# A Mamba layer with an FP4 feed-forward: the diagonal conv taps are built one per weight group instead of one per two

## The edit

The diagonals of tile i are built behind group i (before: behind group 2i). Their store is issued behind the load of step i + 8 (before: 2i + 6). Building tile g still waits for the store of tile g - 2, whose buffer it takes.

```diff
@@ block.sync
-            if s >= 6 and s % 2 == 0 and s // 2 - 3 < ND:
-                i = s // 2 - 3
+            if s >= 8 and s - 8 < ND:
+                i = s - 8
                 sp.wait_ge(diag_set, KC * (i + 1))
                 sp.dma_start(tap_d[i], diag[i % 2][:, :, :]).then_inc(diag_stored[i % 2], 16)
@@ block.scalar
-            if g % 2 == 0 and g // 2 < ND:
-                i = g // 2
-                if i == 0:
+            if g < ND:
+                if g == 0:
                     act.wait_ge(taps_loaded, 16)
-                if i >= 2:
-                    act.wait_ge(diag_stored[i % 2], 16 * (i // 2))
+                if g >= 2:
+                    act.wait_ge(diag_stored[g % 2], 16 * (g // 2))
                 for k in range(KC):
-                    nc.scalar.activation(diag[i % 2][:, k, :], ident[:, :], ACT.Copy,
-                                         scale=taps[:, i, k:k + 1]).then_inc(diag_set, 1)
+                    nc.scalar.activation(diag[g % 2][:, k, :], ident[:, :], ACT.Copy,
+                                         scale=taps[:, g, k:k + 1]).then_inc(diag_set, 1)
```

## The computation

```python
def fp4_quant_dequant(x):
    xb = x.reshape(shape[:-1] + (shape[-1] // BLOCK, BLOCK))
    scale = jnp.maximum(jnp.max(jnp.abs(xb), axis=-1, keepdims=True) / 6.0, jnp.float32(1e-12))
    xn = xb / scale
    idx = jnp.searchsorted(_MID, jnp.abs(xn))
    return (_GRID[idx] * jnp.sign(xn) * scale).reshape(shape)
...
xc = lax.conv_general_dilated(x_branch.transpose(0, 2, 1), conv_w, window_strides=(1,),
                              padding=[(D_CONV - 1, 0)], feature_group_count=D_INNER, ...)
...
xn = _layernorm(x, axis=-1)
x = x + attn(xn, W_in, conv_w, conv_b, W_x, A_log, D_param, dt_bias, W_out) + ffn(xn, w_gate, w_up, w_down)
```

## The kernel as it stood

| what | value |
|---|---|
| median of 3 runs | 5503.01 us (5499.39 to 5504.99) |
| profiled execution | 5503.01 us, span 5501.1 us |
| PE busy | 4912.3 us (89%) |
| DVE (VectorE) busy | 4675.6 us (85%) |
| ACT (ScalarE) busy | 2864.2 us (52%) |
| POOL (GpSimd) busy | 3959.6 us (72%) |

### Its profile

One profiled execution on the slowest core, in us unless ns is written; L12 is line 12 of the kernel. 1 busy time (PEld: TensorE's weight loads), 2 busy tenths in 40 slices (PEclk: granted clock), 3 DMA queues, 4 the chain that ended last, 5 costly groups with the idle time before them and its releaser, 6 DMA issues.

```text
span 5501.1 us, 79462 instructions
## 1 busy us (share of the span) xinstructions
PE 4912.3 (89%) x22020; PEld 3237.7 (59%) x22020; DVE 4675.6 (85%) x5783; ACT 2864.2 (52%) x4719; POOL 3959.6 (72%) x2042
## 2 busy tenths in 40 slices
PE   2899999999999688989989989889898998998967
PEld 1788888888887245555545545445555554555544
DVE  9666666767675199999999999999999999999997
ACT  2111111111111467777677777677776777777755
POOL 5233333333332299999999999999999999999996
PEclk9999999999999899999999999999999999999979
DMA  2111111111110223232223323232323232332221
GB/s 79 39 42 42 42 42 42 42 42 42 42 42 31 94 78 99 87 113 88 92 91 110 93 82 104 95 97 89 99 87 114 88 94 89 110 93 87 89 84 65
DMA packets 292071, 423.42 MB, mean 77 GB/s; under 512 B 33873, under 2 KB 123985, under 8 KB 287585
## 3 DMA queue, kind: packets, MB, share of 16 engines
q1 hardware_dynamic: 291680, 419.02, 24.5%
HBM read 348.62 MB, written 70.29 MB: 76 GB/s over the span
## 4 chain that ended last, share of the span: by engine, by line
DVE 17%; PE 16%; issue 15%; POOL 10%; ACT 9%; DVEq 1%; DMA 0%; POOLq 0%; ACTq 0%; SPq 0%
DVE hs L1156 11%; POOL v L961 6%; DVE acc L1170 6%; PE mm L1218 5%; ACT decay L1122 4%; PE ht L1281 3%; PE mm L1227 3%; PE mm L1269 2%; POOL hw L971 2%; PE yw L1291 1%; PE mm L1235 1%; POOL dt L990 1%; DVEq L821 1%; ACT L1131 1%; POOL sz L986 1%
## 5 line engine op out<-in xcount | busy, mean ns | idle before, releaser
L961 POOL TENSOR_TENSOR v<-u,b_rep 128x1024 f32<-128x1024 f32 x1024 | 2403.4, 2362 | 151.0 <-DVE hs L1156 146.7
L1122 ACT ACTIVATE decay<-dt,a_neg 128x512 f32<-128x512 f32 x2048 | 1391.4, 687 | 735.8 <-DVE hs L1156 714.7
L1281 PEld LDWEIGHTS ht<-ident,hs 128*128 128x128 f32 x6400 | 784.4, 145 | 1191.4 <-issue 689.7
L1156 DVE TENSOR_TENSOR_SCAN hs<-decay,v 128x512 f32<-128x512 f32 x1024 | 1223.6, 1213 | 180.6 <-POOL v L961 116.5
L1156 DVE TENSOR_TENSOR_SCAN hs<-decay,carry,v 128x512 f32<-128x512 f32 x1024 | 1284.3, 1271 | 49.9 <-ACT decay L1122 35.9
L1281 PE MATMUL ht<-ident,hs 128*128 128x128 f32 x6400 | 1022.8, 284 | 308.7 <-DVE acc L1170 155.9
L1170 DVE SCALAR_TENSOR_TENSOR acc<-ht,c_now,acc 128x512 f32<-128x512 f32 x1600 | 1164.7, 728 | 18.6 <-PE ht L1281 17.5
L491 ACT ACTIVATE sg<-gate 128x512 f32<-128x512 f32 (+1 forms) x192 | 108.1, 563 | 1333.3 <-PE up L537 1333.3
L971 POOL TENSOR_TENSOR hw<-hs,c_rep 128x512 f32<-128x512 f32 x448 | 571.2, 1275 | 10.4 <-DVE hs L1156 10.4
L1218 PE MATMUL mm<-x_in,w_in 128*128 128x512 f32 x1024 | 543.8, 641 | 25.2 <-DMA x_in<-xnt_d 17.6
L1269 PE MATMUL mm<-w_out,yt 128*128 128x512 f32 x1024 | 506.9, 601 | 9.2 <-ACT xb L1029 5.7
(11 more groups left out here) (127 smaller groups left out, 7884.7 us busy)
## 6 DMA issues: line engine op xcount, KB each, us to landing
b_rep<-ssm_d SPq DMA_DIRECT2D x512, 256.0 KB, 3.4
tap_diag<-tap_d SPq DMA_DIRECT2D x128, 256.0 KB, 3.5
w_out<-in_L_attn_W_out SPq DMA_DIRECT2D x32, 1024.0 KB, 6.9
rtb<-res_d SPq DMA_DIRECT2D x128, 256.0 KB, 4.1
c_rep<-ssm_d SPq DMA_DIRECT2D x448, 64.0 KB, 3.3
xt<-in_L_attn_x SPq DMA_DIRECT2D x64, 256.0 KB, 2.8
xnt_d<-xntb SPq DMA_DIRECT2D x64, 256.0 KB, 2.7
rt<-in_L_attn_x SPq DMA_DIRECT2D x64, 256.0 KB, 2.6
```

The lines of the kernel that those rows point to most:

```text
L961: nc.gpsimd.tensor_tensor(v[k % 2][:, j:j + 2, :], u[g][:, j:j + 2, :], b_rep[k % 4][:, :].unsqueeze(1).broadcast_to([P, 2, CL]), ALU.mult ...
L1122: nc.scalar.activation(decay[n % 3][:, :], dt[g][:, j, :], ACT.Exp, scale=a_neg[:, GD * g + j, s:s + 1]).then_inc(decay_ready, 1)
L1156: nc.vector.tensor_tensor_scan(h[k % 2][:, j, :], decay[n % 3][:, :], v[k % 2][:, j, :], carry[:, s, GD * g + j:GD * g + j + 1] if c.secon ...
L1281: last = nc.tensor.transpose(ht[add_no[k, t] % 2][:, j, :], h[k % 2][:, j, t * P:(t + 1) * P], ident[:, :])
```

## A guess before measuring

VectorE, never idle in the weight phase, would stall behind late stores through ScalarE's copy: six waits of 6.8 us give 41 us, and 5503 + 41 = 5544 us, range 5534 to 5552.

## Measured

New time over old: 1.0060, so slower.

The changed kernel takes 5537.5 us (median of 4 runs, 5530.4 to 5541.1) against 5501.6 us before (4 runs): ratio 1.0060, 95% interval 1.0047 to 1.0073, so it is 35.9 us slower. Over all 14 runs on record of the changed kernel the median is 5534.2 us (5528.4 to 5541.1), 33.2 us above the median of 25 runs of the kernel before, 5501.1 us.

A forecast was written before the change was run, and what follows sets the result against it.

The forecast's parts named there:

- The pairing of waits: Weight phase: ScalarE at group g waits for store g - 2, so for normalisation g + 3; groups 2 to 7 wait, six times.
- the extra work on ScalarE fits its slack: Weight phase: 1.26 us of diagonals in every step, not every second, would fit ScalarE's slack in the 4.21 us step.
- the closed chain: Weight phase, subtraction to next subtraction through normalisation, load issue, store, diagonals, copy and handovers: 11.0 us instead of 4.2.
- the way from a subtraction to the next normalisation: Chain term in the weight phase, from VectorE's subtraction to the normalisation: 3.8 us.
- nothing is given back: After the stalls, VectorE has no idle time in the rest of the phase; the next starts behind a common end.
- the handovers: Chain term in the weight phase, beside diagonals 1.26 and copy 0.60: about 0.3 us.
- The other terms: Rest of the chain in the weight phase: normalisation 1.41 us, load issue 0.4, store 3.2.
- The first stall: VectorE's subtraction due at 25.42 us waits for group 2's copy until 32.2: 6.8 us.
- The way out that was weighed against it: ScalarE's idle time (2.45 us before a copy) and four turned banks swallow the waits, leaving 5503 us; same 0.04.

## Afterwards

### Why the prediction was right about the cause and 7 us too high in the size

**The main cause is shown.** Each store of a tile of diagonals was put so late that it depends on work that comes after the point at which ScalarE waits for its buffer. ScalarE's program is in order, so the next group's copy is held behind the diagonals, VectorE's subtraction behind the copy, and the next normalisation on GpSimd, which the next store waits for, behind VectorE. Six waits of VectorE, 37.5 us together less some 4 us that come back, are the loss; the weight phase ends at 178.2 us instead of 144.3. With the stores issued two load steps sooner and everything else as in the changed kernel, the phase ended at 144.1 us and the kernel took 5500.4 us, against 5501.1 us for the kernel before in the same comparison. With the diagonals built at the old pace and only the stores moved four load steps later, it ended at 178.4 us and took 5537.2 us. Lateness alone makes the loss, and the faster pace alone makes none.

**The pairing of waits was read correctly.** The prediction said that the diagonals behind group g wait for store g - 2, which is issued behind the normalisation of the rows of step g + 3, so that the wait repeats six times, for groups 2 to 7. The trace has exactly six, and 49.6 us of ScalarE's idle time before them ended with a store.

**That the extra work on ScalarE fits its slack was right.** 1.26 us of diagonals in every step beside a copy of 0.60 us fit a step of 4.21 us. With four buffers instead of two, the same doubled pace and the same late stores gave 5500.3 us, against 5501.1 us before.

**The sum was too high by 7 us, for two mis-sized terms.** The prediction added up one turn of the closed chain, from a subtraction of VectorE to the next one, to 11.0 us, 6.8 us more than a step before, and took that six times: 41 us. The phase grew by 34.0 us.

**The first term is the way from a subtraction to the next normalisation; "nothing is given back" was wrong with it.** The prediction took 3.8 us for it, as before. It measured 34.87 - 31.76 = 3.11 us. The difference is one instruction, the mask at line 116: 0.42 us after a stall, 1.10 us in an undisturbed step, where it starts while GpSimd is scaling back (line 151). In a stall GpSimd runs out of work, and VectorE finds it idle. Six times 0.68 us are 4.1 us of the 37.5 us given back, which leaves 33.4 us; the phase grew by 34.0 us. The reason given, that VectorE has no idle time in the rest of the phase, is not quite so either: it waits 3.1 us in the steps of w_down, in both kernels, and the delay did not use that up.

**The second term is the handovers, which were overestimated.** Diagonals, copy and handovers were put at 1.26 + 0.60 + 0.3 = 2.16 us, the 0.3 without a measured time behind it; from the start of the diagonals to the start of the subtraction the trace has 41.65 - 39.86 = 1.79 us. The copy starts at 41.04, 0.10 us before the diagonals end (39.86 + 1.28), and the subtraction 0.04 us after the copy. The other terms held: normalisation 1.41, load issue 0.40 against 0.4, store 3.18 against 3.2. So one turn of the chain took 3.11 + 1.41 + 0.40 + 3.18 + 1.79 = 9.89 us instead of the predicted 11.0, and 6 x (9.89 - 4.21) = 34.1 us instead of 41. The first stall was 6.2 us instead of 6.8. The predicted 5544 us stand against 5537.5 us measured, the predicted 41 us against 35.9. Part of that closeness is luck: the four runs lie about 2 us above what the phase explains, and the median over all 14 runs on record, 5534.2 us, is at the very bottom of the predicted range of 5534 to 5552 us.

**The way out that was weighed against it did not come.** The prediction weighed that ScalarE's idle time and the four PSUM banks of transposed tiles would swallow the waits. ScalarE's slack took only 49.6 - 37.5 = 12.1 us of its six waits, 2 us of each; for the rest no step went on until the wait was over. The banks did not help: TensorE waited for GpSimd only. Where more of the wait overlaps with a step, more is absorbed: with the stores one load step sooner, ScalarE waited 20.1 us for stores, VectorE only 8.0 us for ScalarE, and after 6 x 0.68 = 4.1 us given back at the mask, about 4 us were left; the phase ended 4.2 us later than before and the kernel took 5508.2 us.

### What to carry to other kernels

For every wait that recycles a buffer, write down which work its release depends on, and compare that with the step in which the wait stands: if the release needs work of a later step, a slack of microseconds on the waiting engine is little help (here it took 2 us of each wait), because the pipeline becomes a serial chain. The cost goes in jumps, not in proportion (here the phase grew by 0, 4.2 and 34.0 us for stores of tile i behind load i + 6, i + 7 and i + 8), and here either moving the release or adding buffers took all of it away. When pricing a stall, do not reuse the durations of the busy step unchanged: an instruction that was slow only while another engine was running beside it gets faster (here the mask, 0.42 us for 1.10).

### What the runs showed of the hardware

VectorE's mask at line 116 (tensor_scalar, 128x512, 32 bits) takes 0.42 us when GpSimd is idle and 1.10 us when it starts inside GpSimd's tensor_tensor of 1.05 us. Timeline of the kernel before, 17.5 to 19.8 us:

```profile
17.96 1.05 POOL L151 TENSOR_TENSOR w_q<-w_t,w_small 128x512 f32<-128x512 f32 x1
...
18.19 1.10 DVE L116 TENSOR_SCALAR w_m<-w_t 128x512 int32<-128x512 int32 x1
```

and a step of the same kernel in which the mask comes after GpSimd, from its timeline of 60 to 130 us:

```profile
93.70 1.05 POOL L151 TENSOR_TENSOR w_q<-w_t,w_small 128x512 f32<-128x512 f32 x1
...
94.86 0.42 DVE L116 TENSOR_SCALAR w_m<-w_t 128x512 int32<-128x512 int32 x1
```

and a step of the kernel with the stores one load step sooner in which a short stall moved the mask to the end of GpSimd's instruction, from its timeline of 20 to 46 us:

```profile
31.79 1.05 POOL L151 TENSOR_TENSOR w_q<-w_t,w_small 128x512 f32<-128x512 f32 x1
...
32.70 0.42 DVE L116 TENSOR_SCALAR w_m<-w_t 128x512 int32<-128x512 int32 x1
```

In the first pair the mask ends 0.28 us after GpSimd does (19.29 against 19.01), as if it had been held until then; in the second it starts 0.11 us after GpSimd's end and is short. GpSimd keeps its 1.05 us in all three. The Trainium skill, page "SBUF — State Buffer", section "Who interferes with whom", says that VectorE and GpSimd share one pair of ports, that tensor_scalar can take it in its 2-port modes, and that whoever issues first holds it for the whole instruction while the other fully blocks. The trace agrees with who waits. A block up to the recorded end of GpSimd would end the first mask at 19.01 + 0.42 = 19.43 us, and it ended at 19.29, 0.14 us sooner. The third pair shows the same 0.14 us: its mask starts that much before GpSimd's recorded end (32.70 against 32.84) and is not held at all. So the hold ends about 0.14 us before the recorded end; whether the two engines really overlap there, or the end of GpSimd's record lies late, no run shows.
